# One-hots of a segment sum: eight compares with a number per partition in odd steps, one two-operand compare in even steps

## What was changed

In odd steps that have edges, the one-hots are made by eight `tensor_scalar` compares of 128x128, each with one number per partition. In the other steps they are made, as before, by one `tensor_tensor` compare of 128x1024 with both operands broadcast. What is written is the same.

```diff
-                def make_onehots(h, slot, use):
+                def make_onehots(h, slot, use, by_block):
 ...
                     dve.tensor_scalar(half_base[:, :], half_base[:, :], float(HALF), None, ALU.add)\
                        .then_inc(base_moved, 1)
+                    if by_block:
+                        for k in range(BLOCKS):
+                            oh = dve.tensor_scalar(onehot[:, slot, k, :], place[:, :], in_block[:, slot, k:k + 1], None,
+                                                   ALU.is_equal)
+                        oh.then_inc(onehot_made, 1)
+                        return
                     dve.tensor_tensor(onehot[:, slot, :, :], place[:, :].unsqueeze(1).to_broadcast([P, BLOCKS, P]),
                                       in_block[:, slot, :].unsqueeze(2).to_broadcast([P, BLOCKS, P]), ALU.is_equal)\
                        .then_inc(onehot_made, 1)
 ...
                         if has_half(i, s):
-                            make_onehots(h, 1 - s, i - 3 + s)
+                            make_onehots(h, 1 - s, i - 3 + s, s == 1 and has_edges(i))
```

## The computation

```python
edge_in = concatenate([edges, nodes[receivers], nodes[senders]], axis=-1)
h = relu(edge_in @ We1 + be1)
new_edges = h @ We2 + be2
agg = segment_sum(new_edges, receivers, num_segments=nodes.shape[0])
h2 = relu(concatenate([agg, nodes], axis=-1) @ Wn1 + bn1)
new_nodes = h2 @ Wn2 + bn2
x = layernorm(x + new_nodes)
```

## The kernel as it stood

| | before |
|---|---|
| median of 3 runs | 902.2 us |
| profiled execution, its own time | 898.55 us |
| its span | 896.8 us |
| PE (TensorE matmul) busy | 864.1 us (96%) |
| DVE (VectorE) busy | 707.0 us (79%) |
| POOL (GpSimd) busy | 649.9 us (72%) |
| ACT (ScalarE) busy | 426.0 us (48%) |
| granted TensorE clock, mean share of full speed | 0.983 |

### Profiler output for the unedited kernel

The page is one execution under the profiler, slowest core; times in us unless marked ns, Lnnn a source line. Parts: engine busy times, 40 slices in busy tenths (PEclk is TensorE's granted clock), DMA queues, the critical chain, the costliest instruction groups (busy, mean ns, idle before and its releaser), DMA issues.

```text
span 896.8 us, 31009 instructions
## 1 busy us (share of the span) xinstructions
PE 864.1 (96%) x8293; PEld 764.1 (85%) x8293; DVE 707.0 (79%) x2721; ACT 426.0 (48%) x888; POOL 649.9 (72%) x604
## 2 busy tenths in 40 slices
PE   6889999999999999999999999999999999999984
PEld 6678988889888888898888888888988888889874
DVE  7336878887887887887887887888888788788786
ACT  1334455554554554544544545545455455454431
POOL 6677777777777777777777777777777777777200
PEclk8699999999999999999999999999999999999998
DMA  4487889999889888898998998988988988989761
GB/s 99 101 205 179 219 224 235 214 230 228 223 224 230 222 223 227 228 227 218 232 220 220 229 218 226 235 212 227 235 217 222 228 224 224 227 226 229 189 170 58
DMA packets 384844, 188.78 MB, mean 211 GB/s; under 512 B 186393, under 2 KB 368898, under 8 KB 384817
## 3 DMA queue, kind: packets, MB, share of 16 engines
q1 hardware_dynamic: 150333, 78.72, 37.0%
q10 hardware_dynamic: 215668, 90.44, 36.7%
q0 software_dynamic: 18816, 19.31, 10.4%
HBM read 136.58 MB, written 51.75 MB: 210 GB/s over the span
## 4 chain that ended last, share of the span: by engine, by line
PE 91%; DVE 5%; issue 1%; DMA 1%; ACT 1%; POOL 0%; ACTq 0%; DVEq 0%; SPq 0%; POOLq 0%
PE ps_nh L834 20%; PE ps_msg L807 10%; PE ps_nh L799 10%; PE ps_msg L780 10%; PE ps_s L731 7%; PE ps_eh L748 5%; PE ps_new L816 5%; PE ps_node L789 4%; PE ps_eh L768 3%; PE ps_er L718 3%; PE ps_er L740 3%; PE ps_eh L762 3%; PE ps_s L762 2%; PE ps_eh L750 1%; PE ps_eh L749 1%
## 5 line engine op out<-in xcount | busy, mean ns | idle before, releaser
L607 POOL DMA_INDIRECT sender<-in_x,gather_ids x196 | 228.8, 1167 | 59.8 <-issue 59.2
L603 POOL DMA_INDIRECT edge_recv<-in_x,gather_ids x196 | 218.8, 1117 | 67.1 <-issue 61.6
L612 POOL DMA_INDIRECT edge_recv<-in_x,gather_ids x196 | 200.3, 1022 | 60.1 <-issue 51.2
L1031 ACT ACTIVATE nhid<-ps_nh,bn_c 128x512 f32<-128x512 f32 x196 | 135.4, 691 | 189.2 <-PE ps_nh L834 154.9
L834 PE MATMUL ps_nh<-onehot,windows 128*128 128x128 f32 x1568 | 217.2, 282 | 0.0
L834 PEld LDWEIGHTS ps_nh<-onehot,windows 128*128 128x128 f32 x1568 | 190.1, 191 | 16.7 <-issue 16.6
L1340 DVE SCALAR_TENSOR_TENSOR sum_t<-ps_msg,bn_c,node_t 128x512 f32<-128x512 f32 x98 | 73.6, 751 | 90.8 <-PE ps_msg L807 80.1
L1387 DVE TENSOR_TENSOR onehot<-place,in_block 128x1024 f32<-128x1024 f32 x98 | 120.1, 1226 | 0.0
L1346 DVE BATCH_NORM_STATS2 stats<-ps_new 128x6 f32<-128x64 f32 x784 | 112.1, 217 | 4.5 <-PE ps_new L816 4.5
L799 PEld LDWEIGHTS ps_nh<-node_t,wn_xx 64*128 64x128 f32 x1568 | 95.5, 188 | 22.3 <-issue 22.3
L799 PE MATMUL ps_nh<-node_t,wn_xx 64*128 64x128 f32 x1568 | 109.2, 279 | 4.3 <-ACT nhid L1031 4.3
(11 more groups left out here) (133 smaller groups left out, 1260.5 us busy)
## 6 DMA issues: line engine op xcount, KB each, us to landing
windows<-messages SPq DMA_DIRECT2D x784, 65.0 KB
messages<-rec ACTq DMA_DIRECT2D x97, 260.0 KB
xt<-in_x ACTq DMA_DIRECT2D x195, 128.0 KB
out<-res ACTq DMA_DIRECT2D x97, 256.0 KB
xwin<-in_x SPq DMA_DIRECT2D x196, 96.0 KB
edge_recv<-in_edge_attr ACTq DMA_DIRECT2D x97, 128.0 KB
edge_recv<-in_x,gather_ids POOLq DMA_INDIRECT x392
rel_b<-rels SPq DMA_DIRECT2D x49, 128.0 KB
```

What stands on the lines that cost most here:

```text
L603: pool.indirect_dma_start(out=edge_recv[:, s, u, D:2 * D], out_offset=None, in_=x, in_offset=bass.IndirectOffsetOnAxis(ap=gather_ids[:, s, ...
L607: pool.indirect_dma_start(out=sender[:, s, u * D:(u + 1) * D], out_offset=None, in_=x, in_offset=bass.IndirectOffsetOnAxis(ap=gather_ids[: ...
L612: pool.indirect_dma_start(out=edge_recv[:, s, u, D:2 * D], out_offset=None, in_=x, in_offset=bass.IndirectOffsetOnAxis(ap=gather_ids[:, s, ...
L1031: act.activation(nhid[:, w, :], ps_nh2[w][:, :], ACT.Relu, bias=bn1_c[:, 0:1]).then_inc(n_relu, 1)
```

## On the chip

The kernel now needs 0.97% less time.

| | after |
|---|---|
| median of 4 runs | 893.3 us (892.64 to 894.09) |
| before, median of 4 runs | 901.4 us (900.35 to 904.17) |
| ratio after/before | 0.9903, 95% interval 0.9877 to 0.9929 |
| profiled execution, its own time | 894.09 us |
| its span | 892.3 us |

A forecast was written before the change was run, and what follows sets the result against it. The prediction took TensorE to set the pace; some 12 us of added VectorE work would vanish in idle time and GpSimd counted nothing, so the sum was 0 us on the path: 902 us, range 896 to 909.

The forecast's parts named there:

- TensorE sets the pace where the change acts: In the chain that ended last, 91% TensorE and 5% VectorE, TensorE's multiplications run through a pair without waiting for one-hots.
- The one-hots are not on the path: In odd steps, one-hots are ready at 403.89 us and TensorE takes them at 406.81, 2.9 us later: 0 us on the path.
- The price on VectorE: In 47 odd steps, eight compares at 1.5 us replace 1.22 us: 0.2 to 0.3 us longer each, some 12 us over the run.
- The idle time before the sum: VectorE stands idle 1.53 us after centring and scaling in an odd step, which takes up 0.3 us whole.
- No row shows TensorE waiting for GpSimd, so I count nothing either way: GpSimd's gathers, 0.94 us undisturbed and 1.21 beside VectorE's 512-element compares, may be held or freed; nothing counted.

## Review

### Why the prediction was wrong

I forecast 902 us, no change, in a range of 896 to 909, and the kernel took 893.3 us, 0.97% faster. **The main cause:** one long two-operand compare of VectorE (1.22 us) in an odd step held one of GpSimd's gathers, 1.62 us in place of 0.94, among the eight that fill the buffer of the even edge group. The round of that buffer (TensorE's release, eight gathers, landing, TensorE's next transposes) was as long as TensorE's pair of steps, so TensorE waited for the last gathers to land. Eight short compares let the gather in (0.94 and 0.95 us): the last gather ends some 12.25 us after the release in place of some 13.18, and the waits are gone. In the profiled executions, from 200 to 820 us, 16 of 37 starts of the even edge transposes were late, by 2.31 us in all, and with the change none.

**"TensorE sets the pace where the change acts": nearly right, and the small rest was the whole effect.** The chain is 91% TensorE before and 92% after. I concluded from an unbroken row of multiplications in one step that nothing else counted. In the pair that I had looked at there were 0.44 us between the starts of two groups of transposes, in others 0.56, 0.72 and 0.90 us. A timeline of one pair can miss a wait that comes in every second or third pair.

**"The one-hots are not on the path": right.** They are used 2.5 us after they are made, and were used 2.9 us after in the kernel before. Their consumer was the wrong place to look.

**The price on VectorE: somewhat too low.** I put the eight compares at 1.5 us and the extra at 0.2 to 0.3 us. They take 1.68 us, and from their start to the next instruction is 1.60 us where it had been 1.13 us, 0.47 us more. The idle time before the sum took it up as forecast, falling from 1.53 to 1.08 us. With the long compare kept and VectorE made just as late by a copy that nothing uses, the kernel took 898.47 us against 900.53 us for the kernel before, ratio 0.9986 (0.9965 to 1.0007): being late costs nothing that shows and does not bring the gain.

**"No row shows TensorE waiting for GpSimd, so I count nothing either way": the step that failed.** I had seen that gathers grow beside VectorE's instructions (1.21 us in place of 0.94) and that GpSimd is nearly as full as TensorE (72% busy, but with 0.30 us between one gather and the next it hardly stands free), and wrote that the missing long instruction might free it. The term was then set to zero because no row that I had showed such a wait. The chain of waits of the kernel before has it, though: the landing of a sender gather, 4.40 us, then TensorE's transposes, at 592 to 597 us. What showed in place of the zero is 8.1 us of the median, of which the waits found in the profiled executions explain only a part (see what stays open).

How the hold works shows in these rows of the kernel before (VectorE's timeline, then GpSimd's):

```profile
402.67 1.22 DVE L1387 TENSOR_TENSOR onehot<-place,in_block 128x1024 f32<-128x1024 f32 x1
...
411.81 1.24 DVE L1387 TENSOR_TENSOR onehot<-place,in_block 128x1024 f32<-128x1024 f32 x1
...
403.08 1.62 POOL L603 DMA_INDIRECT edge_recv<-in_x,gather_ids  x1 [0.30 <-issue]
...
411.79 0.94 POOL L603 DMA_INDIRECT edge_recv<-in_x,gather_ids  x1 [0.30 <-issue]
```

The gather of 403.08 us starts inside the compare and ends at 404.70 us, 0.81 us after the compare's end at 403.89. The one of 411.79 us starts 0.02 us ahead of the next long compare and takes its usual 0.94 us, and the compare takes 1.24 us. From 200 to 820 us it is so throughout: each of the 42 gathers that start inside a long compare ends 0.81 or 0.82 us after the compare's end, and each of the 66 that are under way when one starts takes 0.94 or 0.95 us. So the long compare holds a gather only if that starts while the compare runs, and until the compare ends.

The Trainium skill, "SBUF — State Buffer", section "SBUF: two separate sides", says that a VectorE instruction with two SBUF inputs and a GpSimd operation that reads SBUF exclude each other, whichever starts first. That the gather waits when the compare was first agrees with the trace, by the 1.62 us. That the compare waits when the gather was first does not show: the 66 compares that start inside a gather take 1.22 to 1.25 us, the others 1.22.

The Trainium skill, in the same section of the same page, says that whichever is first keeps the ports for its whole instruction. The version with the compare cut agrees: eight two-operand compares of 128 elements in place of the long one, same operands and 1.70 us in all, left the gathers beside them at 0.94 to 1.09 us and brought the kernel to 894.15 us, ratio to before 0.9937 (0.9917 to 0.9956), within the intervals as good as eight compares with a number per partition (0.9903, 0.9877 to 0.9929). What counts is how long one instruction is.

**Where it bites.** GpSimd's twelve gathers of a pair, at 0.94 us and 0.30 us apart, would need 15.0 us of TensorE's 16.94. That looks like slack, but eight of the twelve belong to the even group and can only run between TensorE's release of that buffer and its next use. The release (the end of L720), the last of the eight gathers (the first is the one at 411.79 us above) and the next use (L718), in the kernel before:

```profile
409.61 0.38 PE L720 MATMUL ps_s<-ident,sender 128*128 128x128 f32 x2
...
421.95 1.22 POOL L607 DMA_INDIRECT sender<-in_x,gather_ids  x1 [0.30 <-issue]
...
425.68 0.60 PE L816 MATMUL ps_new<-ident,sum_t 128*128 128x128 f32 x4
426.24 0.63 PE L718 MATMUL ps_er<-ident,edge_recv 128*128 128x128 f32 x4
```

and in the kernel after, with the first two gathers as well:

```profile
407.00 0.38 PE L720 MATMUL ps_s<-ident,sender 128*128 128x128 f32 x2
...
408.32 0.95 POOL L603 DMA_INDIRECT edge_recv<-in_x,gather_ids  x1 [0.30 <-issue]
409.57 1.75 POOL L607 DMA_INDIRECT sender<-in_x,gather_ids  x1 [0.30 <-issue]
...
418.68 0.95 POOL L607 DMA_INDIRECT sender<-in_x,gather_ids  x1 [0.31 <-issue]
...
423.51 0.60 PE L718 MATMUL ps_er<-ident,edge_recv 128*128 128x128 f32 x4
```

Before, the release is at 409.99 us, the eight gathers run from 411.79 to 423.17 us, and the transposes start at 426.24 us, 3.07 us after the last gather's end on GpSimd and 0.12 us late. After the change the last gather ends at 419.63 us and the transposes start at 423.51 us: 3.88 us for the landing, 0.8 us more.

The eight gathers themselves are hardly shorter with the change (11.31 against 11.38 us): one beside the even step's long compare is now held to 1.75 us, which the kernel before, whose gathers lay otherwise, escaped. The gain appears as an earlier start, 0.94 us after the release where it had been 1.80. What the hold is worth at one and the same start is seen in two kernels without one gather of an odd group, in which GpSimd is always ready at the release and starts 0.81 to 0.82 us after it. Between 200 and 800 us the eight gathers take 12.4 us with the long compare in 26 of 35 groups (10.8 in the others), and TensorE is late in many; with eight short compares they take 11.4 us in all 36, and TensorE's even transposes are never late in that stretch. The difference is two gathers: the held one, 1.61 us, and the one after it, which is then held by another VectorE instruction, 1.22 us; with the short compares each takes 0.95 us.

Two runs show that this round and not GpSimd's sum is what limits. With one gather of an odd group left out of the kernel before, it took 901.25 us against 900.15 for the kernel before, with GpSimd idle and TensorE still waiting. With one gather of an even group left out instead, and VectorE's program untouched, it took 892.74 us against 900.53, as fast as the change, although the gather beside the long compare still took 1.61 us.

**What stays open.** The profiled executions differ by 4.5 us, the medians by 8.1 us. Of the 4.5, the late transposes from 200 to 820 us are 2.31 and those from 80 to 200 us 0.55 (0.90 against 0.35 us). Another 1.5 us lies at the very first gathers, near 66 us: from TensorE's message multiplications to the even transposes it is 3.06 us before and 1.58 us after. With eight two-operand compares it is 3.01 us, and with the long compare and the copy 2.46 us, so this piece does not go with the compare's length. Counted from the first of the loop's even transposes, at 85.9 us before, to the last, 44 pairs of steps take 749.3 us before and 745.6 with the change; they take 745.7 with eight two-operand compares and 745.9 with an even gather left out, but 749.6 with the long compare and the copy. So in the loop the profiled executions fall into the two groups that the cause asks for, but 3.7 us apart and not 8. How much the waits were in the executions that were not profiled is not known, and the profiled one of the kernel before, 898.55 us, is faster than each of its four timed beside the change; the kernel before also scatters more (900.35 to 904.17 us against 892.64 to 894.09), which would suit waits that come and go, but that is argued only. Why the gathers settle where they do, with holds that fill GpSimd's pair up to TensorE's 16.94 us in both kernels, is not known either.

### What to carry to other kernels

An engine that feeds another through a buffer is limited by that buffer's round (release, fill, landing, use), and slack in its sum over a loop does not show that the round has any. Before a change to VectorE is called off the path, look for gathers that start inside its long instructions, follow them to whoever reads the rows, and compare the distances between starts over many rounds, not one. If such a hold sits in a tight round, cutting one long instruction into short ones can be worth more than the time it adds.

### What the runs showed of the hardware

- A gather issued by GpSimd that starts during a two-operand VectorE instruction of 1.22 us ends 0.81 to 0.82 us after that instruction's end: 403.08 to 404.70 us in the kernel before, 409.89 to 411.63 us with a compare ending at 410.81 us in the kernel with eight two-operand compares. Undisturbed it takes 0.94 us.
- Back-to-back short instructions of VectorE, eight in 1.68 to 1.70 us with no idle time between them, let a gather in: 0.94 to 0.95 us beside the compares with a number per partition, 0.94 to 1.09 us beside the two-operand ones.
- An fp32 compare of 128x128 with a number per partition costs what one with two operands does: 1.68 and 1.70 us for eight.
- Not every VectorE instruction holds a gather. In the kernel before, from 200 to 820 us, 37 gathers start 0.35 us into a 0.69 us addition that reads PSUM and SBUF (`rec<-ps_msg,be2n_b`) and take 0.94 or 0.95 us; 73 start 0.29 to 0.43 us into a 0.69 us multiplication with both inputs in SBUF (`res<-res,rstd`) and take 1.07 to 1.22 us.
